# Two scales for the expert weights instead of one, and their halves cut from the third lead step on

## The chip, the cores and the metric

The kernel runs on one core of one Trainium2 chip. The metric is device time in microseconds (us) of one execution; the median of several runs is compared. In the profile PE is TensorE, ACT ScalarE, DVE VectorE, POOL GpSimd and SP SyncE, the queue that issues most transfers; L12 is line 12 of the kernel before.

## The reference

The input x has 64 x 128 = 8192 rows (tokens) of 256 numbers. Two blocks follow each other, each on a layer norm of its input and added to it:

```python
norm_adj = adj * deg_inv_sqrt[:, None] * deg_inv_sqrt[None, :]      # 128 x 128
x = x + norm_adj @ (layernorm(x) @ gnn_weight) + bias               # GNN block
...
logits = xt @ Wg + bg                                               # 8 experts
top_vals, top_idx = jax.lax.top_k(logits, 2)                        # two for each token
h = jax.nn.silu(xt @ w1) * (xt @ w3)                                # w1, w3: 256 x 512
y = y + g[:, None] * (h @ w2)                                       # w2: 512 x 256
```

The reference takes every expert on every token; since the weight g is zero for all but two experts, the kernel computes only those two.

## The kernel before, in words

**Numbers as halves.** The expert products are made in float16 pairs. Every number is scaled by a power of two and cut into a high half (rounded to float16) and a low half (the rest); a product is high x high + high x low + low x high, so each weight block of 128 x 128 is used in three matmuls. The weights have one scale for all eight experts. It comes from the largest squared norm: TensorE multiplies each expert's weights by themselves into one PSUM bank (`square_weights`, L1337), VectorE keeps the diagonals (`take_diagonal`, L1159), TensorE sums them (`sum_diagonal`, L1351), VectorE takes the maximum (`largest`, L1166), ScalarE its root (L713) and VectorE makes powers of two from it (`scales`, L947): `w_scale` for the cutting, `silu_scale`, `up_scale` and `y_scale` to undo it behind the products. An expert has three pieces of 128 x 1024 (W1, W3, W2). ScalarE makes their high halves (`high_weights`, L696) and VectorE the low ones (`low_weights`, L971). The halves lie in the same buffer as the float32 weights, two slots ahead: expert k's halves are written over the float32 weights of expert k - 2, so ScalarE waits for the low halves of that one.

**Lead steps.** The tokens are taken in 16 groups of 512 (4 x 128). Steps 0 to 5 are lead steps (`lead_step`, and `last_lead_step` for step 5), each with one group n: statistics of the next group and its first normalisation (`statistics1`, `inverse(n + 1, 0)`, `normalise1`); adjacency products z on TensorE that ScalarE copies out (`take_z`, L658); GNN products (L1286, L1288); residual and its statistics on VectorE (`residual`, L851); second normalisation on ScalarE (`normalise2`, L676) after a root (L611) and `inverse(n, 1)` (L840, L841); high and low parts of the rows (L685 on ScalarE, L520 on GpSimd); the rows turned on TensorE, copied out (`take_rows`, L666), and the router product (L1320). One or two steps later VectorE takes the two best experts (`route`, from L876) and the places of the tokens in the experts' regions in DRAM (`places`, from L909), and GpSimd scatters the rows there (L548).

**Order of the work.** There is no scheduler: each engine's instruction list is written out by hand, the engines run their lists in strict order, and semaphores join them. In step 4 (`n == PAIRS`, the name `cutting`) the lists also hold the diagonal, maximum, root and scales, the cutting of experts 0 and 1, and the early table. Step 5 cuts experts 2, 3 and 4 and the high halves of 5, and step 6 the rest. In step 5 ScalarE has `take_z(n, 2)`, experts 2 and 3 around `take_z(n, 3)`, root, expert 4, `normalise1(n + 1)`, both `take_rows`, root, expert 5, `normalise2`; VectorE has `route(n - 2)`, two residuals, `low_weights(2)`, statistics, `places`, two residuals, `inverse(n + 1, 0)`, `low_weights(3)`, `low_weights(4)`, `inverse(n, 1)`, `route(n - 1)`.

**Tiles.** A tile is 256 rows of one expert. There are 71, the last four of 128. Steps 6 to 15 do one group and two tiles each, step 16 two tiles, and the rest follows one after another, some in a hardware loop. Which expert a tile has is only known when the tokens are counted. Tables hold it: `located` (L988) writes for a range of tiles the expert (`tile_expert`), the first row in DRAM and the place of the weights. It is called four times: in step 4 (`early_table`, tiles 0 to 4), after step 6 (tiles 5 to 16), after step 12 (17 to 40), and inside the order of the tiles, behind tile 22, for the rest. For each tile SP loads the rows turned (L423); TensorE makes four pairs of up products (L1416); ScalarE applies SiLU (L637, with `silu_scale`) and makes the high half of the hidden activation (L627); VectorE multiplies both sides (L1131, with `up_scale`) and makes the low half (L1117); TensorE makes the down products of the tile before (L1387); VectorE scales y (L1150) by a gate that holds `y_scale` (L1142); GpSimd adds it to the output in DRAM (L562). The first tile waits for the low halves of all eight experts (L1403). `read_meta` (L1093) reads what stands beside the rows, and `take_target` (L1104) waits until an earlier addition is done.

TensorE waits in step 4 for the early table before the router (L1504). SP loads weights in four pairs of experts, the last after step 0.

## Time and profile before

| | us |
|---|---|
| median of 3 runs | 808.77 (806.75 to 809.05) |
| the profiled execution | 803.7 |
| its span, first to last instruction | 801.9 |
| TensorE busy in the span | 718.7 (90%) |
| VectorE busy | 537.8 (67%) |
| ScalarE busy | 415.3 (52%) |
| GpSimd busy | 403.7 (50%) |

The shares are means over a lead part and a tile part that differ. The lead part ends with the first expert product at 128.76 us, in the seventh of the 40 slices of the page. A timeline row gives the start, the busy time, the engine, the line, the operation with what it writes and reads, how many instructions are merged in it, and in brackets the idle time ahead of it and what ended it.

### The profile page before, as it was taken

To read this page: it belongs to the slowest core of one execution; us is meant where nothing else is said; L and a number is where in the kernel's file an instruction comes from. 1 tells how busy PE (TensorE), PEld (TensorE's weight loads), DVE (VectorE), ACT (ScalarE), POOL (GpSimd) and SP (SyncE) were. 2 spreads that over 40 slices of the span, in tenths; PEclk is the share of its full clock that TensorE was granted. 3 is DMA by queue.
4 is the path that set the end of the run, shared out by engine and by line. 5 is a ranking of instruction groups with operands and counts; after the bars stand their busy time and mean duration, and the time that the engine had idled before them with its cause. 6 is when DMAs were issued, how large, how long until landed. Compare 5 with 4: busy or idle time off the path is not lost.

```text
span 801.9 us, 22611 instructions
## 1 busy us (share of the span) xinstructions
PE 718.7 (90%) x6559; PEld 619.7 (77%) x6561; DVE 537.8 (67%) x1946; ACT 415.3 (52%) x1007; POOL 403.7 (50%) x419
## 2 busy tenths in 40 slices
PE   4986455999999999999999999999999999999972
PEld 3875334788887887888788888888888888888962
DVE  4678896778777877687886656556565655656542
ACT  3767793566675766677524434343443434444431
POOL 2267342766676667566665534343443434343332
PEclk9998767899999999999999999999999999999997
DMA  8983152365554656354465555453535445353431
GB/s 283 373 323 109 65 134 74 119 125 128 149 134 96 134 127 140 85 109 102 82 122 129 112 93 75 62 80 57 81 55 78 67 66 75 57 77 56 66 48 20
DMA packets 146562, 87.52 MB, mean 109 GB/s; under 512 B 97585, under 2 KB 138162, under 8 KB 146482
## 3 DMA queue, kind: packets, MB, share of 16 engines
q1 hardware_dynamic: 120306, 50.54, 26.5%
q0 software_dynamic: 26176, 35.94, 24.4%
q8 instruction: 47, 0.77, 0.4%
q14 instruction: 33, 0.27, 0.1%
HBM read 21.88 MB, written 46.47 MB: 85 GB/s over the span
## 4 chain that ended last, share of the span: by engine, by line
DMA 25%; issue 16%; PE 11%; DVE 10%; POOL 4%; ACT 1%; POOLq 1%; DVEq 0%; ACTq 0%
DMA out_dram<-y,target 25%; PE bank L1416 6%; DVE y L1150 5%; POOL out_dram L562 3%; PE bank L1387 3%; PE bank L1288 1%; POOL routed L548 1%; DVE shared L1117 1%; DVE shared L1131 1%; PE bank L1271 1%; PE bank L1320 0%; ACT rows_t L666 0%; DVE stats L832 0%; POOL rows L520 0%; DVE h L851 0%
## 5 line engine op out<-in xcount | busy, mean ns | idle before, releaser
L1416 PE MATMUL bank<-xt,weights 128*128 128x256 f16 (+1 forms) x3408 | 383.1, 271 | 11.1 <-DVE weights L971 9.9
L1416 PEld LDWEIGHTS bank<-xt,weights 128*128 x3408 | 327.5, 98 | 54.3 <-issue 13.1
L562 POOL DMA_INDIRECT out_dram<-y,target x138 | 215.9, 1565 | 270.6 <-DVE y L1150 233.1
L637 ACT ACTIVATE silu<-bank,silu_scale 128x256 f32<-128x256 f32 (+1 forms) x284 | 131.9, 465 | 172.3 <-PE bank L1416 127.7
L1387 PE MATMUL bank<-weights,shared 128*128 x1656 | 192.9, 273 | 4.8 <-DVE shared L1117 1.8
L1387 PEld LDWEIGHTS bank<-weights,shared 128*128 128x128 f16 x1656 | 160.3, 98 | 27.6 <-issue 8.5
L627 ACT CAST shared<-shared 128x256 f16<-128x256 f32 (+1 forms) x284 | 111.8, 394 | 114.9 <-DVE shared L1131 114.6
L548 POOL DMA_INDIRECT routed<-rows,slot_index x128 | 128.4, 1003 | 57.5 <-issue 56.9
L1131 DVE SCALAR_TENSOR_TENSOR shared<-bank,up_scale,silu 128x256 f32<-128x256 f32 (+1 forms) x284 | 129.6, 473 | 22.4 <-ACT silu L637 20.2
L1117 DVE TENSOR_TENSOR shared<-shared 128x256 f16<-128x256 f32 (+1 forms) x284 | 132.9, 468 | 15.7 <-ACT shared L627 3.4
L1110 DVE CAST target<-staged 128x2 uint32<-128x2 int32 (+1 forms) x71 | 12.0, 169 | 136.0 <-DMA out_dram<-y,target 135.9
L1288 PE MATMUL bank<-gw_sb,zt 128*128 128x256 f32 x256 | 77.5, 428 | 0.0
L520 POOL TENSOR_TENSOR rows<-xn,rows 128x256 f16<-128x256 f32 x64 | 47.2, 941 | 57.0 <-ACT rows L685 56.9
L1150 DVE TENSOR_SCALAR y<-bank,gate 128x256 f32<-128x256 f32 x138 | 60.5, 478 | 8.3 <-PE bank L1387 7.9
L1288 PEld LDWEIGHTS bank<-gw_sb,zt 128*128 128x128 f32 x256 | 46.2, 201 | 12.6 <-issue 1.6
L658 ACT COPY zt<-bank 128x256 f32<-128x256 f32 x64 | 23.4, 367 | 45.6 <-PE bank L1271 44.6
L1271 PE MATMUL bank<-adj_t,xn 128*128 128x128 f32 x256 | 40.4, 295 | 6.9 <-ACT xn L619 6.8
L1271 PEld LDWEIGHTS bank<-adj_t,xn 128*128 128x128 f32 x256 | 38.6, 209 | 9.7 <-ACT xn L619 3.7
L851 DVE TENSOR_TENSOR h<-bank,xg 128x256 f32<-128x256 f32 x56 | 22.9, 415 | 27.2 <-PE bank L1288 27.2
L676 ACT ACTIVATE xn<-h,shift,inv_std 128x256 f32<-128x256 f32 x64 | 35.5, 594 | 9.8 <-DVE shift L841 9.8
L1320 PE MATMUL bank<-wg,rows_t 128*128 128x8 f16 x384 | 13.3, 167 | 27.8 <-ACT rows_t L666 20.5
L1320 PEld LDWEIGHTS bank<-wg,rows_t 128*128 128x128 f16 x384 | 11.3, 97 | 31.2 <-ACT rows_t L666 23.4
(166 smaller groups left out, 542.9 us busy)
## 6 DMA issues: line engine op xcount, KB each, us to landing
weights<-in_L_ffn_W_dram SPq DMA_DIRECT2D x24, 512.0 KB, 9.4
out_dram<-h SPq DMA_DIRECT2D x16, 512.0 KB, 3.7
xg<-in_x_dram SPq DMA_DIRECT2D x14, 512.0 KB, 5.3
out_dram<-y,target POOLq DMA_INDIRECT x138
routed<-pad_rows SPq DMA_DIRECT2D x8, 264.0 KB, 3.1
routed<-rows,slot_index POOLq DMA_INDIRECT x128, 2.5
xt<-routed SPq DMA_TRANSPOSE x71
xr<-routed SPq DMA_DIRECT2D x67, 8.0 KB
```

The source lines that it names most:

```text
L520: nc.gpsimd.tensor_tensor(rows16[:, n % ROWS, t, D:2 * D], xn2[:, par, t, :], rows16[:, n % ROWS, t, 0:D], ALU.subtract).then_inc(low_read ...
L548: pool.indirect_dma_start(routed, bass.IndirectOffsetOnAxis(ap=slot_index[:, n % ROWS, k, t:t + 1], axis=0), rows[:, n % ROWS, t, :], None ...
L562: pool.indirect_dma_start(out, bass.IndirectOffsetOnAxis(ap=target[:, par, c:c + 1], axis=0), y[:, par, c, :], None, compute_op=ALU.add).t ...
L627: nc.scalar.copy(hh[:, par, 0, hc, 0:width(i)], hid[:, hc, 0:width(i)]).then_inc(hid_high, 1)
L637: nc.scalar.activation(silu[:, hc % 2, 0:width(i)], bank[hc][:, 0:width(i)], ACT.Silu, scale=silu_scale[:, 0:1]).then_inc(silu_ready, 1)
L1117: nc.vector.tensor_tensor(hh[:, par, 1, hc, s], hid[:, hc, s], hh[:, par, 0, hc, s], ALU.subtract).then_inc(hid_low, 1)
L1131: nc.vector.scalar_tensor_tensor(hid[:, hc, 0:width(i)], bank[hc][:, TILE:TILE + width(i)], up_scale[:, 0:1], silu[:, hc % 2, 0:width(i)], ...
L1150: scaled = nc.vector.tensor_scalar(y[:, par, c, :], y_bank(i, par, c), gate[:, par, c:c + 1], None, ALU.mult)
L1271: mm = nc.tensor.matmul(bank[t % 2][:, c * P:(c + 1) * P], xn[:, par, t, c * P:(c + 1) * P], adj_t[:, :], start=True, stop=True)
L1288: mm = nc.tensor.matmul(o, zt[:, t % 2, c * P:(c + 1) * P], gw_sb[:, c, :], start=False, stop=(c == KC - 1))
L1387: mm = nc.tensor.matmul(y_bank(i, par, c), hh[:, par, a, hc, c * P:(c + 1) * P], halves[:, bass.ds(w + ((4 + b) * PIECE + hc * D), D)], st ...
L1416: mm = nc.tensor.matmul(bank[hc][:, side * TILE:side * TILE + width(i)], halves[:, bass.ds(w + ((2 * side + a) * PIECE + k * HID + hc * P) ...
```

## The change

Experts 0 to 3 get one scale and 4 to 7 another. The scales have two columns. The squares of the first four experts are summed up for themselves, so diagonal, maximum, root and scales come twice, in steps 2 and 4, and TensorE starts the second sum when the first maximum is taken. Each of steps 2, 3 and 4 cuts two experts (0 and 1, 2 and 3, 4 and 5) at the places where step 4 cut two before; step 5 cuts 6 and 7, and step 6 none. Since a tile's expert decides its scale, every `located` also writes three scales for each tile (seven more instructions), and VectorE copies a tile's three scales to `scale_now` one tile ahead; ScalarE and VectorE wait for that copy.

```diff
+        def scale_begun(n):
+            return n // PAIRS_SHARING - 1 if n % PAIRS_SHARING == 0 and 0 < n <= PAIRS else None
...
             def lead_step(n, par):                      # ScalarE
-                cutting = n == PAIRS
+                begun = scale_begun(n)
+                k = PAIR * (n - PAIRS_SHARING)
...
-                if cutting:
-                    act.wait_ge(norm_ready, 1)
+                if begun is not None:
+                    act.wait_ge(norm_ready, begun + 1)
                     nc.scalar.activation(norm[:, 2:3], norm[:, 1:2], ACT.Sqrt).then_inc(root_ready, 1)
                 take_z(n, 3)
-                if cutting:
-                    high_weights(0)
+                if k >= 0:
+                    high_weights(k)
                 normalise1(n + 1, 1 - par)
                 take_z(n + 1, 0)
                 take_z(n + 1, 1)
-                if cutting:
-                    high_weights(1)
+                if k >= 0:
+                    high_weights(k + 1)
...
             def last_lead_step(n, par):                 # ScalarE
                 take_z(n, 2)
-                high_weights(2)
+                high_weights(E - 2)
                 take_z(n, 3)
-                high_weights(3)
                 root(n + 1, 0, stats1_ready, std1_ready)
-                high_weights(4)
                 normalise1(n + 1, 1 - par)
+                high_weights(E - 1)
                 take_rows(n - 1, 0)
                 take_rows(n - 1, 1)
                 root(n, 1, stats2_ready, std2_ready)
-                high_weights(5)
                 normalise2(n, par)
...
             def last_lead_step(n, par):                 # VectorE
                 route(n - 2, par)
                 residual(n, par, range(0, 2))
-                low_weights(2)
                 statistics1(n + 1, 1 - par)
                 places(n - 2, par)
                 residual(n, par, range(2, G))
+                low_weights(E - 2)
                 inverse(n + 1, 0, std1_ready, norm1_ready)
-                low_weights(3)
-                low_weights(4)
                 inverse(n, 1, std2_ready, norm2_ready)
+                low_weights(E - 1)
                 route(n - 1, 1 - par)
...
+            def scales_of_tiles(c0, c1):                # VectorE, in located
+                n = c1 - c0
+                table.mark(nc.vector.tensor_scalar(tile_tmp[:, 0, 0:n], tile_expert[:, c0:c1], float(SHARING), None,
+                                                   ALU.is_lt))
+                for j, of_half in enumerate((silu_scale, up_scale, y_scale)):
+                    table.link(nc.vector.tensor_scalar(tile_tmp[:, 1, 0:n], tile_expert[:, c0:c1], float(SHARING),
+                                                       of_half[:, 1:2], ALU.is_ge, ALU.mult))
+                    table.link(nc.vector.scalar_tensor_tensor(tile_scale[:, c0:c1, j], tile_tmp[:, 0, 0:n], of_half[:, 0:1],
+                                                              tile_tmp[:, 1, 0:n], ALU.mult, ALU.add))
...
+            def take_scale(i, par):
+                nc.vector.tensor_copy(scale_now[:, par, :], tile_scale[:, bass.ds(i, 1), :].rearrange("p n k -> p (n k)")
+                                      ).then_inc(scale_taken, 1)
...
+                if is_first(i):                         # VectorE, tile
+                    take_scale(i, par)
                 read_meta(i, par)
+                if not is_last(i):
+                    take_scale(i + 1, 1 - par)
+                dve.wait_ge(scale_taken, i + 1)
...
+                act.wait_ge(scale_taken, i + 1)         # ScalarE, tile
...
-                if q == 0:                              # TensorE, square_weights
+                if q % PAIRS_SHARING == 0:
+                    if q:
+                        pe.wait_ge(sum_taken, q // PAIRS_SHARING)
                     nc.tensor.matmul(bank[SUM][:, :], ones[:, :], pad_rows[:, 0, 0:D].bitcast(BF16),
                                      start=True, stop=False)
```

In VectorE's `lead_step` the same names stand in place of `cutting`: `take_diagonal`, `largest` and `scales` run where a scale is begun, `low_weights(k)` behind the first two residuals and the places, and `low_weights(k + 1)` at the end; the early table stays in step 4. In step 6 the calls of `high_weights` and `low_weights` are gone. SiLU, the hidden activation and the gate read `scale_now`. (The comments to the right were added here.)

## Rows read from the trace of the kernel before

**Rows 1.** Windows: busy us of each engine, granted clock, DMA share, GB/s

```profile
38.00:52.00 14.00, 11.89 (x132) 10.18 (x131) 9.02 (x49) 9.36 (x22) 8.78 (x15) 1.00 1.07 383
52.00:65.50 13.50, 11.63 (x131) 9.95 (x130) 10.22 (x47) 9.11 (x21) 10.48 (x16) 1.00 0.59 210
65.50:87.30 21.80, 10.94 (x82) 8.69 (x82) 19.18 (x73) 15.15 (x27) 15.62 (x21) 0.69 0.37 117
87.30:109.00 21.70, 11.17 (x80) 8.71 (x79) 19.00 (x52) 17.74 (x23) 10.00 (x14) 0.74 0.42 99
109.00:128.70 19.70, 7.76 (x33) 5.51 (x33) 18.18 (x51) 10.95 (x17) 1.28 (x2) 0.67 0.27 82
400.00:600.00 200.00, 199.39 (x1827) 178.13 (x1825) 125.37 (x420) 81.14 (x228) 89.79 (x66) 1.00 0.53 87
```

**Rows 2.** Waits of TensorE, 128 to 430 us: total, times, longest

```profile
PE bank L1416 <- DVE weights L971: 9.9, 1, 9.9
...
PE bank L1286 <- DVE h L851: 3.6, 2, 1.9
...
PE bank L1416 <- DVE shared L1131: 0.5, 1, 0.5
```

**Rows 3.** Timeline of ScalarE, steps 2 and 4: start, us, instruction

```profile
38.14 0.30 ACT L611 ACTIVATE std<-mean_var,eps 128x4 f32<-128x4 f32 x1
...
65.30 0.30 ACT L611 ACTIVATE std<-mean_var,eps 128x4 f32<-128x4 f32 x1
...
71.04 3.23 ACT L696 ACTIVATE weights<-weights,w_scale 128x1024 f16<-128x1024 f32 x3 [2.17 <-DVEq L964]
...
82.18 2.07 ACT L676 ACTIVATE xn<-h,shift,inv_std 128x256 f32<-128x256 f32 x4 [1.58 <-DVE shift L841]
...
85.96 1.32 ACT L685 CAST rows<-xn 128x256 f16<-128x256 f32 x4
```

**Rows 4.** Timeline of VectorE, steps 4 and 5

```profile
62.44 0.69 DVE L1162 TENSOR_TENSOR silu<-bank,ident 128x512 bf16<-128x512 f32 x1 [0.34 <-PE bank L1346]
64.72 0.25 DVE L876 SCALAR_TENSOR_TENSOR logits<-bank,logit_scale,bg_sb 128x32 f32<-128x32 f32 x1 [1.59 <-PE bank L1320]
...
82.07 3.77 DVE L971 SCALAR_TENSOR_TENSOR weights<-weights,w_scale 128x1024 f16<-128x1024 f32 x3
86.63 0.25 DVE L876 SCALAR_TENSOR_TENSOR logits<-bank,logit_scale,bg_sb 128x32 f32<-128x32 f32 x1 [0.80 <-PE bank L1320]
...
91.57 0.42 DVE L851 TENSOR_TENSOR h<-bank,xg 128x256 f32<-128x256 f32 x1 [1.73 <-PE bank L1288]
...
95.82 1.40 DVE L832 BATCH_NORM_STATS2 stats<-xg 128x6 f32<-128x256 f32 x4
...
101.10 7.33 DVE L971 SCALAR_TENSOR_TENSOR weights<-weights,w_scale 128x1024 f16<-128x1024 f32 x6
```

**Rows 5.** Timelines of ScalarE, TensorE and VectorE, last lead step to first tile

```profile
103.20 1.89 ACT L666 COPY rows_t<-bank 128x1024 f16<-128x1024 f16 x2
...
110.72 0.61 ACT L658 COPY zt<-bank 128x256 f32<-128x256 f32 x2
...
117.75 1.13 PE L1288 MATMUL bank<-gw_sb,zt 128*128 128x256 f32 x4
128.76 6.87 PE L1416 MATMUL bank<-xt,weights 128*128 128x256 f16 x48 [9.87 <-DVE weights L971]
...
132.04 0.48 DVE L1131 SCALAR_TENSOR_TENSOR shared<-bank,up_scale,silu 128x256 f32<-128x256 f32 x1 [2.84 <-ACT silu L637]
...
137.10 0.99 ACT L666 COPY rows_t<-bank 128x1024 f16<-128x1024 f16 x1
```

**Rows 6.** Timeline of VectorE inside the late table

```profile
419.01 0.23 DVE L1036 TENSOR_SCALAR tile_tmp<-tile_tmp,whole 128x30 f32<-128x30 f32 x1
419.28 0.19 DVE L1038 TENSOR_TENSOR tile_expert<-tile_expert,tile_tmp 128x30 f32<-128x30 f32 x1
```

**Rows 7.** Timeline of VectorE, one tile of the tile part

```profile
503.31 0.17 DVE L1110 CAST target<-staged 128x2 uint32<-128x2 int32 x1 [2.80 <-DMA out_dram<-y,target]
```

More of the change, by code:

```diff
@@ L77, in build @@
     PAIRS = E // PAIR
+    SCALES = 2
+    SHARING = E // SCALES
+    PAIRS_SHARING = PAIRS // SCALES
     FREE = 2
@@ L637, in tile @@
                     nc.scalar.activation(silu[:, hc % 2, 0:width(i)], bank[hc][:, 0:width(i)], ACT.Silu,
-                                         scale=silu_scale[:, 0:1]).then_inc(silu_ready, 1)
+                                         scale=scale_now[:, par, 0:1]).then_inc(silu_ready, 1)
                     if hc >= 1:
@@ L687, in high_weights @@
             def high_weights(k):
-                if k == 0:
-                    act.wait_ge(scale_ready, 1)
+                which = k // SHARING
+                if k % SHARING == 0:
+                    act.wait_ge(scale_ready, which + 1)
                 to, source = k * 2 * SLOT, (k + FREE) * SLOT
@@ L697, in high_weights @@
                                          weights[:, source + j * PIECE:source + (j + 1) * PIECE],
-                                         ACT.Identity, scale=w_scale[:, 0:1]).then_inc(w_high, 1)
+                                         ACT.Identity, scale=w_scale[:, which:which + 1]).then_inc(w_high, 1)
             act.wait_ge(consts_ready, 1)
@@ L764, in step @@
                         take_z(n, 1)
-                    if is_first(n, LEAD + 2):
-                        high_weights(6)
-                    else:
+                    if not is_first(n, LEAD + 2):
                         root(n - 1, 1, stats2_ready, std2_ready)
@@ L945, in cut_router, with scales @@
                 dve.wait_ge(wg_ready, 1)
[L947 to L951 removed]
+            one_scale = Steps(dve, scale_step)
+            def scales(h):
+                one = one_scale
+                at = slice(h, h + 1)
+                dve.wait_ge(root_ready, h + 1)
                 powers(one, norm[:, 2:3], low2[:, :], inv2[:, :])
[L954 to L959 removed]
+                nc.vector.tensor_scalar(w_scale[:, at], inv2[:, :], 2.0 ** 12, None, ALU.mult)
+                nc.vector.tensor_scalar(silu_scale[:, at], low2[:, :], 2.0 ** -13 / X_SCALE, None, ALU.mult)
+                nc.vector.tensor_scalar(up_scale[:, at], inv2[:, :], 2.0 ** -9 / X_SCALE, None, ALU.mult)
                 one.link(nc.vector.tensor_tensor(cube2[:, :], low2[:, :], low2[:, :], ALU.mult))
[L962 removed]
+                one.link(nc.vector.scalar_tensor_tensor(y_scale[:, at], cube2[:, :], 2.0 ** -19, low2[:, :],
                                                         ALU.mult, ALU.mult))
@@ L966, in low_weights @@
             def low_weights(k):
-                to, source = k * 2 * SLOT, (k + FREE) * SLOT
+                to, source, which = k * 2 * SLOT, (k + FREE) * SLOT, k // SHARING
                 for j in range(3):
@@ L1141, in tile @@
                 dve.wait_ge(tanh_ready, i + 1)
-                nc.vector.tensor_scalar(gate[:, par, 0:parts(i)], tanh[:, par, 0:parts(i)], 1.0, y_scale[:, 0:1], ALU.add, ALU.mult
+                nc.vector.tensor_scalar(gate[:, par, 0:parts(i)], tanh[:, par, 0:parts(i)], 1.0, scale_now[:, par, 2:3], ALU.add, ALU.mult
                                         ).then_inc(gate_ready, 1)
@@ L1174, in lead_step @@
             def lead_step(n, par):
-                cutting = n == PAIRS
+                begun = scale_begun(n)
+                k = PAIR * (n - PAIRS_SHARING)
                 statistics1(n + 1, 1 - par)
-                if cutting:
-                    take_diagonal()
+                if begun is not None:
+                    take_diagonal(begun)
                 if not is_first(n, 2):
@@ L1183, in lead_step @@
                     wg_largest()
-                if cutting:
-                    largest()
+                if begun is not None:
+                    largest(begun)
                 residual(n, par, range(0, 2))
-                if cutting:
-                    scales()
+                if begun is not None:
+                    scales(begun)
+                if n == PAIRS:
                     dve.wait_ge(counts_ready, 1)
@@ L1192, in lead_step @@
                     places(n - 2, par)
-                if cutting:
-                    low_weights(0)
+                if k >= 0:
+                    low_weights(k)
                 residual(n, par, range(2, G))
-                if cutting:
+                if n == PAIRS:
                     early_table()
@@ L1200, in lead_step @@
                     cut_router()
-                if cutting:
-                    low_weights(1)
+                if k >= 0:
+                    low_weights(k + 1)
             def last_lead_step(n, par):
@@ L1481, in lead_step @@
                 gnn(n, 0)
-                if n == PAIRS:
-                    sum_diagonal()
+                if scale_begun(n) is not None:
+                    sum_diagonal(scale_begun(n))
                 z(n, par, 2)
```

46 lines of the change are left out of this document (18 added, 28 removed).

## The prediction

> **What bounds the kernel now.** I read the windows first, then the waits of TensorE, then the timelines of ScalarE and VectorE in the lead steps. The span has two parts. In the tile part TensorE is full: 199.39 of 200 us between 400 and 600 [rows 1]. So what is late at the first expert tile stays late, and a microsecond of another engine costs only where TensorE waits for it. Before 128.7 us TensorE waits and VectorE and ScalarE lead. In the steps without cutting (2 and 3, some 13.5 us each) VectorE is busy for 9.02 of 14.0 and 10.22 of 13.5 us; in steps 4, 5 and the front of 6, where all eight experts are cut, for 19.18 of 21.8, 19.00 of 21.7 and 18.18 of 19.7 [rows 1]. TensorE's longest wait, 9.9 us, is for the last low half, before the first expert product; then two waits of 3.6 us together for the residual, and 0.5 for a hidden activation [rows 2]. The change seems aimed at 5.0 + 3.3 = 8.3 us of free VectorE in steps 2 and 3.
>
> **What the change does to the lead.** One expert costs ScalarE 3.23 us (three high halves) [rows 3] and VectorE 3.67 (six low ones took 7.33) [rows 4]. Cut are now experts 0, 1 in step 2; 2, 3 in step 3; 4, 5 in step 4; 6, 7 in step 5; none in step 6. In steps 5 and 6 VectorE has 4 x 3.67 = 14.7 us less to do, ScalarE 12.9 less. But a step is a chain that goes back and forth between the two, and both have strict order; so I replay each step with the lengths that the trace shows.
>
> Step 2 becomes a copy of step 4. ScalarE's step 4 goes from 65.30 to 87.28, 21.98 us [rows 3]. In it the second normalisation waited 1.58 us for a shift behind the early table; without a table that is 0.45, so step 2 takes 20.85 us: 38.14 + 20.85 = 59.0, where it ended at about 51.9 (the end of its window [rows 1]): 7.1 later. VectorE's second expert ended at 85.84, 1.4 before ScalarE [rows 4]: here at 57.6, and the next statistics (1.9, the four at 95.82 and their aggregates) end at 59.5.
>
> Step 3: routing starts at 59.5. Without norm and scales ScalarE has its fourth z some 3.3 us later (routing's start 64.72 to the high half at 71.04 is 6.3, of which the norm chain is about 3) [rows 3, 4]. From the high half to the second normalisation are 11.14 us, 10.0 without the table's 1.13 [rows 3]: it starts at 72.8. With it VectorE starts the low halves of expert 3, to 76.5; statistics 1.9; the diagonal 0.69 [rows 4]: routing of step 4 starts at 79.2 (before: 64.72 [rows 4]), 14.4 later.
>
> Step 4 has two experts as before, from routing to routing 86.63 - 64.72 = 21.9 us [rows 4], and the seven table instructions, 1.7 us (below), which stand ahead of the shift that ScalarE waits for, so on the path: routing of step 5 starts at 102.8.
>
> Step 5 decides. From routing to the second residual's statistics are 5.6 us (86.63 to 92.2), from there through statistics, places, residual and inverse 5.3 (95.82 to 101.10) [rows 4]. Now expert 6's low halves (3.67) stand before that inverse: it is done at 102.8 + 14.6 = 117.4. ScalarE had nothing to do until then; only now follow normalisation 2.0, high halves of expert 7 3.2, the turned rows 1.9 and the square root 0.3: 124.9 [rows 3, 5]. VectorE's next instruction is the inverse that needs this root, so it stands idle for 7.5 us with expert 7's low halves and routing queued behind. Then shift 0.4, normalisation 2.0: ScalarE takes z of step 6 at 127.3, not 110.72 [rows 5]: 16.6 later. The GNN products of step 6 follow as before, the last one ending at 118.9 + 16.6 = 135.5 [rows 5]. Before, TensorE then stood waiting until 128.76; now it begins there: **6.7 us later, not earlier**. VectorE, with expert 7 (to 129.0), routing, two residuals (133.2), the 5.3 us as above and about 1.0 for the tile's small operations and two copies, has its first hidden activation at 139.6, before at 132.04 [rows 5]. TensorE is ahead by then, which wins back some 0.5: the rows turned after that tile are taken at 144.2, before at 137.10 [rows 5]: **7.1**. Whoever counts VectorE alone finds the same: added in the lead are a diagonal, a maximum, scales and the table part, about 4.9 us, and the free time taken in steps 2 and 3 is given back in step 5.
>
> The moved halves are put past no instruction of SP or POOL: SP issues in the same order, and its loads for tile 0 (behind the residual of step 5, near 113, and the table) have landed well before 135; POOL's scatters get later but stay inside longer steps (busy 8.78 of 14.0 in step 2 [rows 1]). TensorE's new wait for the first maximum (behind it the router of step 1) is over at about 41.5 when TensorE gets there after 50; the zero product and the diagonal's sum are two instructions in its idle time, nil; if that cover were gone, under 1 us.
>
> TensorE's clock: it was granted 0.69 to 0.74 in the steps that cut, 1.00 in those that didn't [rows 1]. Steps 2 and 3 will now fall too. That can add 0 to 4 us (two steps whose four-product groups double); against it the first 48 products, 6.87 us after the long wait [rows 5], may run warm and give 0 to 1.5 back. I set both to nil together.
>
> **Tables.** Seven instructions more in each of four. A linked one with a scale per partition takes 0.27 us from start to start (419.01 to 419.28) [rows 6]: 6 x 0.27 plus 0.1 = 1.7. The first is counted above. The other three stand on VectorE just where TensorE already waits for VectorE, in steps 7 and 13 (the 3.6 us) and at tile 23 (the 0.5) [rows 2]: 3 x 1.7 = **5.1**, none hidden. Bounds 0 and 5.5. The rows show 0.17 to 0.23 us for instructions of this size, and the gap to the next comes on top. The Trainium skill, VectorE: DVE Perf Modes, section The TRN2 errata, gives a measured fixed term of about 150 cycles at 0.96 GHz, an estimate of 0.156 us; the three tables would then be 3.3 and the sum 10.4. The trace's length from start to start is greater.
>
> **Scale of a tile.** One copy (0.17, as the cast of two elements at 503.31 [rows 7]) and a wait that is long fulfilled, per tile. In the tile part VectorE stands idle 2.80 us a tile for an accumulation in DRAM [rows 7], so 71 copies are hidden; without that cover they would cost 71 x 0.2 = 14. ScalarE's wait before the first SiLU holds back the casts queued behind it until VectorE reaches the tile (139.0), which is in the 7.1.
>
> **Sum.** 7.1 + 5.1 = 12.2 us on a span of 801.9. The profiled execution took 803.7, so 815.9; the median of the runs is 808.77, 5.1 above that execution, so 821.0. A measurement of this kernel can tell about 0.3% (2.4 us) from no change.
>
> **Rivals.**
> A, faster: the moved halves fill VectorE's gaps wherever they are, as the change means them to. Besides the 8.3 us of steps 2 and 3 there are 2.6, 2.7 and 1.5 us free in the next windows [rows 1] and about 2.8 at the first tile: 17.9, less 4.9 of new work, a lead 13 us shorter; with 5.1 for tables 808.8 - 7.9 = 801. It needs the inverse of step 5 not to wait for ScalarE: it decides at a lead end before about 121 instead of 135. For it: both engines have that room. Against: the order in the queues. The Trainium skill, Perfetto Trace Analysis, section Optimization Strategy, says that regimes with different bounds may gain from being interleaved; that is this rival, and the idle time in the windows agrees with it as far as it goes. Chance 0.08.
> B, no change: only the 8.3 us are filled, less 4.9: 3.4 won, 5.1 lost in tables: 810.5. Chance 0.08.
> C, the lead comes out even, and the tables alone cost: 813.9. Chance 0.14.
> D, slower still: steps 3 to 5 run at the low clock throughout (4) and the longer waits of steps 7 and 13 bring it down there (2): 827. Chance 0.14.
> E, the change does not do what it says: the scale of a tile is not there ahead of time and every tile waits for its copy, 71 x 0.2 = 14 more: 835. Chance 0.02.
> The forecast, with 815 to 825 as its own range: 0.54.
>
> From these: slower 0.54 + 0.14 + 0.14 + 0.02 = 0.84, same 0.08, faster 0.08. The range leaves out A, E and the far part of D: 809.5 to 827.5.
>
> **What would show it.** Right: ScalarE's high halves at about 44, 50, 63, 69, 86, 92, 106 and 120 us; a VectorE wait of some 7 us before the reciprocal of step 5; first expert product near 135.5 with no wait for a low half; waits of TensorE for the residual of some 3.5 us each in steps 7 and 13 (together 3.6 before), about 2.2 at tile 23. Wrong: a first expert product before 128, steps 2 and 3 under 17 us each, or those two waits unchanged.

## The result and the profile after

The changed kernel takes 819.95 us (median of 4 runs, 817.91 to 822.98), the kernel before 808.40 (4 runs): a ratio of 1.0149, with a 95% interval of 1.0113 to 1.0185. It is slower by 12 us; 821.0 had been forecast. The profiled execution of the changed kernel took 819.48 us, span 817.6.

Waits of TensorE from 128 to 450 us in the changed kernel (as [rows 2]):

```profile
PE bank L1313 <- DVE h L858: 6.5, 2, 3.6
PE bank L1445 <- DVE shared L1162: 2.5, 1, 2.5
PE bank L1329 <- POOL rows L530: 2.4, 3, 1.0
```

The 9.9 us for a low half is gone. The two waits for the residual have grown from 3.6 to 6.5 us, the one at tile 23 from 0.5 to 2.5.

Timeline of TensorE in the changed kernel, from step 5 to the first expert product:

```profile
125.13 0.48 PE L1347 MATMUL bank<-wg,rows_t 128*128 128x8 f16 x12 [11.56 <-ACT rows_t L677]
...
135.82 1.13 PE L1315 MATMUL bank<-gw_sb,zt 128*128 128x256 f32 x4
136.79 5.40 PE L1445 MATMUL bank<-xt,weights 128*128 128x256 f16 x48
```

Timeline of VectorE in the same stretch:

```profile
115.03 3.64 DVE L980 SCALAR_TENSOR_TENSOR weights<-weights,w_scale 128x1024 f16<-128x1024 f32 x3
118.59 0.17 DVE L847 RECIPROCAL inv_std<-std 128x4 f32<-128x4 f32 x1
118.79 0.16 DVE L848 SCALAR_TENSOR_TENSOR shift<-mean_var,inv_std 128x4 f32<-128x4 f32 x1
126.21 0.18 DVE L847 RECIPROCAL inv_std<-std 128x4 f32<-128x4 f32 x1 [7.26 <-ACT std L621]
...
140.40 0.48 DVE L1162 SCALAR_TENSOR_TENSOR shared<-bank,scale_now,silu 128x256 f32<-128x256 f32 x1
```

And of ScalarE, the first normalisation and the root between which that wait lies:

```profile
118.99 2.07 ACT L629 ACTIVATE xn<-xg,shift,inv_std 128x256 f32<-128x256 f32 x4 [6.52 <-DVE shift L848]
120.97 3.21 ACT L708 ACTIVATE weights<-weights,w_scale 128x1024 f16<-128x1024 f32 x3
...
125.88 0.30 ACT L621 ACTIVATE std<-mean_var,eps 128x4 f32<-128x4 f32 x1
```

TensorE no longer waits for weights, and yet its first expert product starts at 136.79 instead of 128.76 [rows 5]. Low halves of expert 6 (3.64 us) stand ahead of a reciprocal for which ScalarE waits 6.52 us in all; then ScalarE makes expert 7's high halves ahead of a root for which VectorE waits 7.26 us, and TensorE 11.56 us for the rows behind them. Each engine is idle while the other does, among other things, work that nobody needs yet.

How the distance to the profiled execution of before grows is read from the start of the gate instruction of each tile (L1173, before L1142), after minus before, in us:

```
tile                   0     1     2     3    13    14    22    23    24    70
changed kernel      +7.1  +7.2  +8.7  +9.3  +8.9 +11.6 +11.8 +13.7 +14.9 +15.1
kernel before again +2.0    ...               +1.9  +1.9  +1.9  +1.9  +3.5  +2.3
```

7.1 us are lost in the lead, most of the rest in steps 7 and 13 and at tile 23, where the tables are written; from tile 24 on TensorE is full and little changes. The second line is another execution of the kernel before (below). The rise at step 7 is not the table's alone: the two traces without tables of scales and copies (numbers 3 and 11 below) rise there as well, from +5.1 at tile 0 to +6.9 at tile 3 and from +5.2 to +7.1, behind a wait of 1.8 us for GpSimd's rows that the changed kernel, which gets there later, does not meet.

### The profile page after: what moved, and what is told of

It reads as the page before. It is cut to its first block, busy times and chain, and to the rows that moved or that the text cites. A ratio compares the mean times of both kernels' runs of the same rounds, so it can differ in the third digit from the quotient of the medians.

```text
span 817.6 us, 22797 instructions
## 1 busy us (share of the span) xinstructions
PE 726.3 (89%) x6559; PEld 623.9 (76%) x6563; DVE 551.3 (67%) x2055; ACT 414.2 (51%) x1008; POOL 409.2 (50%) x419
## 4 chain that ended last, share of the span: by engine, by line
DMA 27%; PE 20%; issue 19%; DVE 17%; POOL 6%; ACT 6%; SPq 3%; POOLq 1%; DVEq 0%; ACTq 0%
DMA out_dram<-y,target 25%; PE bank L1445 7%; DVE y L1181 5%; PE bank L1315 5%; PE bank L1416 4%; POOL out_dram L572 3%; POOL routed L558 2%; SPq L404 2%; PE bank L1298 2%; ACT rows_t L677 2%; ACT weights L708 2%; DVE shared L1143 2%; DMA out_dram<-h 1%; DVE h L858 1%; DVE stats L839 1%
## 5 line engine op out<-in xcount | busy, mean ns | idle before, releaser
L648 ACT ACTIVATE silu<-bank,scale_now 128x256 f32<-128x256 f32 (+1 forms) x284 | 131.9, 464 | 132.5 <-PE bank L1445 127.4
L558 POOL DMA_INDIRECT routed<-rows,slot_index x128 | 133.0, 1039 | 63.8 <-issue 62.9
L1162 DVE SCALAR_TENSOR_TENSOR shared<-bank,scale_now,silu 128x256 f32<-128x256 f32 (+1 forms) x284 | 129.1, 472 | 17.9 <-ACT silu L648 14.7
L1136 DVE CAST target<-staged 128x2 uint32<-128x2 int32 (+1 forms) x71 | 12.2, 172 | 132.4 <-DMA out_dram<-y,target 132.3
L1315 PE MATMUL bank<-gw_sb,zt 128*128 128x256 f32 x256 | 83.2, 453 | 0.0
L1315 PEld LDWEIGHTS bank<-gw_sb,zt 128*128 128x128 f32 x256 | 49.2, 214 | 14.0 <-issue 2.9
L1298 PEld LDWEIGHTS bank<-adj_t,xn 128*128 128x128 f32 x256 | 40.8, 219 | 14.1 <-ACT xn L629 7.5
L1298 PE MATMUL bank<-adj_t,xn 128*128 128x128 f32 x256 | 42.5, 306 | 10.0 <-ACT xn L629 9.8
```

Source lines behind the costliest of these rows:

```text
L558: pool.indirect_dma_start(routed, bass.IndirectOffsetOnAxis(ap=slot_index[:, n % ROWS, k, t:t + 1], axis=0), rows[:, n % ROWS, t, :], None ...
L648: nc.scalar.activation(silu[:, hc % 2, 0:width(i)], bank[hc][:, 0:width(i)], ACT.Silu, scale=scale_now[:, par, 0:1]).then_inc(silu_ready, 1)
L1162: nc.vector.scalar_tensor_tensor(hid[:, hc, 0:width(i)], bank[hc][:, TILE:TILE + width(i)], scale_now[:, par, 1:2], silu[:, hc % 2, 0:widt ...
L1298: mm = nc.tensor.matmul(bank[t % 2][:, c * P:(c + 1) * P], xn[:, par, t, c * P:(c + 1) * P], adj_t[:, :], start=True, stop=True)
L1315: mm = nc.tensor.matmul(o, zt[:, t % 2, c * P:(c + 1) * P], gw_sb[:, c, :], start=False, stop=(c == KC - 1))
```

## The experiments

All ratios are to the kernel before on the same chip, 5 rounds each unless said.

**1. Tables alone.** The kernel before with the seven operations in each table and the copy for each tile, both branches with the one scale.

```diff
+                scales_of_tiles(c0, c1)                 # in located
+                take_scale(i + 1, 1 - par)              # in tile; users read scale_now
```

> The kernel before with the seven table instructions in each of the four tables and the copy per tile, all with the one scale; the cutting stays in steps 4 to 6. Theory (tables cost where TensorE waits for VectorE, a lead of its own kind costs the rest): 1.7 us in step 4, whose end VectorE sets, plus 3 x 1.7 to 2.3 us at the three later tables: 6.8 to 8.6 us over the kernel before, waits of TensorE for the residual of about 3.4 us each in steps 7 and 13 and about 2.3 us at tile 23. Rival (tables are hidden, the whole loss is the lead): within 1 us of before. Rival (the copy per tile is on the path): 14 us more, 22.

Measured: 818.43 us, ratio 1.0112 (1.0086 to 1.0139), +9.0 us, a little above the 6.8 to 8.6 expected. Waits of TensorE, 128 to 450 us:

```profile
PE bank L1442 <- DVE weights L975: 9.9, 1, 9.9
...
PE bank L1312 <- DVE h L855: 6.6, 2, 3.6
PE bank L1442 <- DVE shared L1157: 2.5, 1, 2.5
```

The first product is at 131.89. The old wait for a low half stays 9.9, and the later waits are those of the changed kernel. So the tables make these, and they cost by themselves most of the result.

**2. Copies alone.** The same with a table filled once instead of the tables' operations.

> The kernel before with only the copy per tile and ScalarE's wait for it; the table of scales is filled once in step 4 for all tiles by three instructions. Theory: the copies are hidden, the three instructions cost 0.8 us on VectorE in step 4: 0 to 1 us over before. Rival (copies on the path): about 14 us over before.

Measured: 808.94 us, ratio 1.0000 (0.9978 to 1.0022). 71 copies and the waits for them cost nothing that can be seen (the interval is 1.8 us to either side). The first product is at 132.2, so in the order of before the early table's seven operations aren't seen to cost anything either (131.89 with them).

**3. Lead alone.** The changed kernel without tables and copies; all tiles read the first scale, so the scale of experts 4 to 7 is left out behind the products.

```diff
-                scales_of_tiles(c0, c1)
-                act.wait_ge(scale_taken, i + 1)
-                                         scale=scale_now[:, par, 0:1]).then_inc(silu_ready, 1)
+                                         scale=silu_scale[:, 0:1]).then_inc(silu_ready, 1)
```

> The changed kernel without tables of scales and without copies: every tile takes the scale of the first four experts (experts 4 to 7 are not given a scale of their own behind the products). Only the new place of the cutting is left. Theory: the first expert product comes about 6.3 us later than before (8.0 in the changed kernel, less 1.7 of the early table): 5 to 6.5 us over before. Rival (the lead is even, tables cost all): 0. Rival (the lead won, tables and copies ate it): 3 to 8 us under before.

Measured: 810.71 us (12 runs, 806.68 to 814.37), ratio 1.0028 (1.0004 to 1.0052), +2.3 us: less than the 5 to 6.5 expected, and more than the nothing of the rival. The wait of 7.26 us before the reciprocal is there unchanged. The first expert product is at 134.8 us, 2.0 earlier than with tables: about the early table's price. The profiled execution was the slowest of the 12, 814.37.

**4. The last lead step in another order.** The changed kernel; ScalarE takes both roots, the normalisations and the rows ahead of expert 7's high halves, VectorE both reciprocals ahead of expert 6's low halves.

```diff
                 root(n + 1, 0, stats1_ready, std1_ready)
-                normalise1(n + 1, 1 - par)
-                high_weights(E - 1)
                 take_rows(n - 1, 0)
-                take_rows(n - 1, 1)
                 root(n, 1, stats2_ready, std2_ready)
+                normalise1(n + 1, 1 - par)
+                take_rows(n - 1, 1)
                 normalise2(n, par)
+                high_weights(E - 1)
...
-                low_weights(E - 2)
                 inverse(n + 1, 0, std1_ready, norm1_ready)
                 inverse(n, 1, std2_ready, norm2_ready)
+                low_weights(E - 2)
```

> The changed kernel with another order in the last lead step alone: VectorE makes both inverses ahead of the low halves of expert 6, ScalarE takes the root of the second norm right after the first half of the rows and cuts expert 7 last. Theory (the 7.3 us that VectorE stands idle before the reciprocal of step 5 are what gives the moved work back): that wait falls under 1 us, some 2.4 us of it come back as a wait for expert 7's high halves, and the first expert product is 4 to 5 us earlier than in the changed kernel: 7 to 8 us over before instead of 11.5. Rival (VectorE's added work sets the lead, not the order): no gain, 11 to 12 us over before.

Measured: 816.49 us, ratio 1.0078 (1.0049 to 1.0107), +6.3 us: 5.7 less than the change by the two ratios, with the same work, and a little better than the 7 to 8 expected. The first product is at 132.3, 4.5 earlier. Timeline of VectorE:

```profile
114.89 0.14 DVE L847 RECIPROCAL inv_std<-std 128x4 f32<-128x4 f32 x1
...
115.34 0.18 DVE L847 RECIPROCAL inv_std<-std 128x4 f32<-128x4 f32 x1
...
115.63 3.67 DVE L980 SCALAR_TENSOR_TENSOR weights<-weights,w_scale 128x1024 f16<-128x1024 f32 x3
...
121.29 3.68 DVE L980 SCALAR_TENSOR_TENSOR weights<-weights,w_scale 128x1024 f16<-128x1024 f32 x3 [1.98 <-ACT weights L708]
```

The 7.26 us have become 1.98, now for the high halves. Up to step 5 the two traces keep together (expert 6's high halves start at 107.67 here, at 107.80 in the changed kernel), so the 4.5 us arise in step 5: they are what the order of its queues cost. The other 3.5 of the 8.0 us by which the lead ends later than in the first trace of before remain.

**5. The kernel before once more,** for a second trace of it (one execution).

> The kernel before once more, for a second trace of it. Theory (its first trace shows an uncommonly good execution, with the full clock in steps 2 and 3, and the lead of a common one is 2 to 4 us longer): granted clock under 1.00 in one of those steps and a first expert product at 130 to 133 us. Rival (the lead is the same in every execution): 128.8 us and 1.00.

Measured: 806.37 us, first product at 130.6. A window of it, columns as in [rows 1]:

```profile
38.00:52.00 14.00, 13.00 (x129) 10.82 (x129) 8.77 (x45) 8.61 (x20) 8.31 (x14) 0.88 1.07 383
```

The first trace has a clock of 1.00 here [rows 1]. The same program was granted the half clock (1.2 GHz) for part of a step that the first execution did at 2.4 GHz throughout; the experiments with tables alone and copies alone have 0.87 in the step after it (52.0 to 65.5) for 1.00 before, and their first products stand at 131.9 and 132.2. Number 12, whose steps 0 to 3 are also those of before, has 0.87 there too and its first product at 131.3. Of these five traces only the first has full clock in both steps.

**6. Scales made for each tile.** Two small VectorE operations in each tile in place of the tables' 28 and the copies.

```diff
-                scales_of_tiles(c0, c1)
...
-                nc.vector.tensor_copy(scale_now[:, par, :], ...)
+                nc.vector.scalar_tensor_tensor(scale_now[:, par, :], scale_diff[:, :], in_second[:, par:par + 1],
+                                               scales_of[:, :, 0], ALU.mult, ALU.add).then_inc(scale_taken, 1)
+            def find_half(i, par):
+                nc.vector.tensor_scalar(in_second[:, par:par + 1], tile_expert[:, bass.ds(i, 1)], float(SHARING), None,
+                                        ALU.is_ge).then_inc(half_known, 1)
```

> The changed kernel with no tables of scales: each tile's three scales are made one tile ahead from its expert by two small VectorE instructions (in the second four or not; difference times that plus the first scale). Theory (tables cost 9.0 with what they bring, the new place of the cutting 2.3, the copies nothing): 2 to 4 us over before, waits of TensorE in steps 7, 13 and at tile 23 as before. Rival (small work per tile costs): 8 us or more over before.

Measured: 815.68 us, ratio 1.0091 (1.0067 to 1.0115), +7.4 us. It gains 4.6 over the change but stays well above lead alone, and above the 2 to 4 us expected. GpSimd's timeline has no gap over 0.6 us from 143.61 to the end of the low parts (171.4): two groups' scatters of 8 and two additions stand ahead of the low parts that TensorE needs. Its end:

```profile
164.04 0.96 POOL L559 DMA_INDIRECT routed<-rows,slot_index  x1 [0.30 <-issue]
165.30 1.62 POOL L573 DMA_INDIRECT out_dram<-y,target  x1 [0.30 <-ACT rows L697]
167.23 1.58 POOL L573 DMA_INDIRECT out_dram<-y,target  x1 [0.30 <-issue]
168.23 3.15 POOL L531 TENSOR_TENSOR rows<-xn,rows 128x256 f16<-128x256 f32 x4
```

So behind the first tile, where VectorE's tables no longer hold TensorE up, GpSimd's queue does (170.28 and 171.44 us). TensorE meets the same wait with lead alone, so it doesn't explain the 5 us between these two. Right behind it, at 174.67, this kernel has a wait of 2.22 us for rows that VectorE copies out (L878), where lead alone has 0.46; but the two traces differ by only 1.1 us at tile 70 (+11.0 and +9.9), so the 5 us between the medians stay open.

**7. Numbers 4 and 6 together.**

> The same with the order of the last lead step as in order5. Theory (order and tables add up: 12.0 less 5.7 less 9.0): 2 to 4 us under before. Rival (with the order mended VectorE's sum sets the lead and only part is left): 0 to 2 us over before.

Measured: 809.39 us, ratio 1.0016 (1.0000 to 1.0033), +1.3 us: the order of the last lead step is worth 6.1 us here, as in number 4. The 2 to 4 us under the kernel before were missed, since number 6 itself had come out higher than expected; the time is the rival's.

**8. Steps 2 to 4 ordered too.** On top of 7, ScalarE takes the second root ahead of the second expert's high halves and the rows right behind them, VectorE the second reciprocal ahead of the early table.

```diff
+                root(n, 1, stats2_ready, std2_ready)
                 if k >= 0:
                     high_weights(k + 1)
-                root(n, 1, stats2_ready, std2_ready)
+                    take_rows(n - 1, 0)
+                    take_rows(n - 1, 1)
...
+                inverse(n, 1, std2_ready, norm2_ready)
                 if n == PAIRS:
                     early_table()
-                inverse(n, 1, std2_ready, norm2_ready)
```

> The same, and in steps 2 to 4 ScalarE takes the root of the second norm ahead of the second expert's high halves and the turned rows right behind them, and VectorE makes that inverse ahead of the early table. Theory (the lead is a chain between two ordered queues; the 4.1 us that ScalarE waits behind the table in step 4, and some 1.5 us a step in steps 2 and 3, are order, not work): 3 to 6 us less than in the run before, so 5 to 10 us under the kernel before; first expert product before 127 us. Rival (VectorE is full by then): under 1 us won.

Measured: 802.61 us, ratio 0.9934 (0.9911 to 0.9958), 5.3 us under the kernel before and 6.6 less than number 7, by the two ratios. The first product is at 124.59.

**9. Tables' scales put off.** The changed kernel, with the scale part of each table made later: between the reciprocals of step 5, in the midst of the first tile of steps 7 and 13, behind tile 26.

```diff
-                scales_of_tiles(c0, c1)                 # in located
...
+                scales_of_tiles(0, EARLY)               # last lead step, before inverse(n, 1)
...
+                    tile(*early(n, par, 0), midway=scales_then, before_y=lambda: take_rows(n - 1))
...
+                                    INTERLEAVED + 4: lambda: scales_of_tiles(MID, NT)})
```

> The changed kernel with the scale part of its tables (six or seven linked VectorE operations, 1.69 us) made at another place of VectorE's order: the early table's between the two reciprocals of the last lead step, those of the middle tables in the midst of the first tile of their step, the late one's behind tile 26. The work is the same, only what queues behind it differs. Theory (the tables cost what they hold up: TensorE waits for h or the shared values behind them, and then runs on at half clock): most of the tables' +9.0 us goes, the time is about +5 us over the kernel before (3.5 to 7), the waits of steps 7 and 13 fall below 1.5 us, and the marks rise by under 1 us at tiles 14 and 23. Rival 1 (VectorE is full in these steps, so 1.7 us of work costs the same wherever it stands): +10 to +13 us, the waits only move. Rival 2 (GpSimd's queue is next behind the first tile, as with the scales made per tile): about +7.5, with waits for GpSimd's rows of 2 us or more around 175 us.

Measured: 813.51 us (10 runs), ratio 1.0060 (1.0037 to 1.0082), +4.9 us. The same 28 operations cost 7 us less. Part of it is gained in the lead, where the early table's seven have moved too: the mark of tile 0 is +4.0 for +7.1, though 1.2 of these 3.1 us are there already at step 3's high halves (64.03 for 65.28), ahead of any table. Waits of TensorE, 128 to 450 us:

```profile
PE bank L1332 <- POOL rows L530: 3.1, 4, 1.0
PE bank L1448 <- DVE shared L1161: 1.0, 1, 1.0
PE bank L1350 <- DVE rows_t L877: 0.9, 2, 0.5
```

Its waits for the residual are 3.4 us (2 times, longest 2.0), as before the change. The first of them is 1.41, the second 2.02, where under 1.5 had been expected of both. At tiles 14 and 23 the marks no longer rise (+4.7, +4.3 at 13 and 14, +7.0 at 22 and 23), but some of the cost comes elsewhere: +5.5 at tile 15, +6.5 at tile 21.

**10. Orders of 8 with tables put off as in 9.**

> The kernel with all the reordered lead steps, but with the scales in tables at the places of tables_deferred, in place of two small operations in each tile. Theory: the lead's gain of some 5 us stays, and the small operations of the tiles are gone: 6 to 10 us under the kernel before. Rival (the small operations in the tiles cost nothing, and a table's run of operations still holds something up): 3 to 5 us under it or less, no better than the one with scales per tile.

Measured: 802.53 us (800.76 to 803.34), ratio 0.9930 (0.9906 to 0.9955), 5.7 us under the kernel before. That is number 8's time, though the tables' operations are back in and the small ones gone; the 6 to 10 us hoped for were missed. TensorE and its first tile:

```profile
120.92 0.28 PE L1318 MATMUL bank<-bias,ones 3*128 3x256 bf16 x1
...
123.37 5.40 PE L1450 MATMUL bank<-xt,weights 128*128 128x256 f16 x48
128.79 0.61 PE L1334 MATMUL bank<-ident,rows 128*128 128x128 f16 x8
130.32 0.62 PE L1334 MATMUL bank<-ident,rows 128*128 128x128 f16 x8 [0.93 <-POOL rows L530]
```

**11. Lead alone, a second trace** (one execution).

> The same kernel as lead_only, for a second trace. If the differences of some us between traces of one kernel come from the clock that each execution was granted in the lead and the first tiles, this one shows other marks than the first (first expert product 132 to 135, marks at tile 70 between +2 and +8 instead of +9.9), with the differences in stretches where the granted clock differs. If the first trace was typical, its marks come again within 1 us.

Measured: 812.29 us; the marks are +5.2 at tile 0 (first trace +5.1), +6.6 at 13 (+7.0), +8.2 at 70 (+9.9), the first product at 134.9 (134.8). The lead repeats within 0.1 us; behind tile 14 the two part by up to 1.7. So the lead end of lead alone came twice; with both traces on executions above the median (810.71), neither shows what the median has less.

**12. The same orders without the change.** The kernel before, one scale, with its steps 4 and 5 ordered as in 8.

```diff
                 root(n + 1, 0, stats1_ready, std1_ready)
-                high_weights(4)
-                normalise1(n + 1, 1 - par)
                 take_rows(n - 1, 0)
-                take_rows(n - 1, 1)
                 root(n, 1, stats2_ready, std2_ready)
-                high_weights(5)
+                normalise1(n + 1, 1 - par)
+                take_rows(n - 1, 1)
                 normalise2(n, par)
+                high_weights(4)
+                high_weights(5)
```

> The kernel before, one scale for all experts, with its fourth and last lead steps ordered in the same way: in the fourth ScalarE takes the second root ahead of the high half of expert 1 and the rows behind that half, VectorE the second reciprocal ahead of the early table; in the last ScalarE does both roots, the normalisations and the rows ahead of the high halves of experts 4 and 5, and VectorE both reciprocals ahead of the low halves of experts 3 and 4. It asks what the order alone is worth without the two scales. Theory 1 (halves that were spread over steps 2 and 3 are what leaves room in the last two lead steps; here the 9.9 us wait for the halves of expert 0 and later ones stays, since their work is as long as before): same as the kernel before within 2 us, or slower. Theory 2 (the order gives the gain by itself, since roots, reciprocals and rows no longer queue behind halves): 4 to 6 us under it, with the first expert product at 125 to 128 us, and then the change buys nothing that the order doesn't.

Measured: 807.30 us (12 runs), ratio 0.9990 (0.9963 to 1.0017): no difference. The first product is at 131.26. Waits of TensorE, 100 to 450 us:

```profile
PE bank L1322 <- ACT rows_t L666: 12.1, 11, 4.8
PE bank L1418 <- DVE weights L973: 9.9, 1, 9.9
PE bank L1288 <- ACT zt L658: 6.1, 1, 6.1
```

The 9.9 us for the last low half is still there: with all eight experts cut in steps 4 to 6 the halves themselves are late, and this order doesn't help. Two scales, the new orders and the tables' scales moved out of TensorE's way are worth 5 to 6 us together (numbers 8 and 10); the orders alone gain nothing, and the early cutting alone, in its old order, costs 2.3 us (number 3).

## Why the prediction was right

**The chain of the lead held.** High halves were forecast at 44, 50, 63, 69, 86, 92, 106 and 120 us; they start at 44.28, 50.44, 65.28, 70.89, 86.80, 92.42, 107.80 and 120.97. The largest miss is 2.3 us, at the first of step 3, and no more than 1.9 of it is left later. That step was cut too short: routing to high half was put at 3.3 us, and took 5.6 (59.65 to 65.28); by the next routing 1.45 us of it were left (80.65 for 79.2). VectorE's wait was forecast at 7.5 and is 7.26; the first product at 135.5, it is 136.79; the first hidden activation at 139.6, it is 140.40; the rows behind the first tile at 144.2, they are taken at 144.17. The mark of tile 0 is +7.1, the forecast's number. The forecast waits for the residual, some 3.5 us each, are 2.89 and 3.60; at tile 23 it is 2.46 for 2.2. That the order of step 5 makes the late lead end for the larger part was shown by number 4, which gives back 4.5 us of the lead without touching the work.

**The clock.** It fell in the new cutting steps, as rival D said: 0.89 and 0.85 between 38 and 59 and 59 and 78 us, where the first trace of before had 1.00 and 0.89.

```profile
38.00:59.00 21.00, 13.70 (x131) 11.38 (x132) 16.68 (x56) 15.36 (x28) 12.64 (x17) 0.89 0.95 340
59.00:78.00 19.00, 13.70 (x114) 11.23 (x114) 14.00 (x48) 13.65 (x24) 11.75 (x15) 0.85 0.21 72
```

The first product was 1.3 us later than forecast, and the first 48 products took 5.40 us instead of 6.87 [rows 5], 1.5 less. "Both to nil together" came out, which is luck as much as reckoning, since both had only bounds (0 to 4, 0 to 1.5).

**The tables were mis-sized in the traces.** 3 x 1.7 = 5.1 was the term. The seven operations run from 159.87 to 161.56 us, 1.69 us, as forecast from [rows 6]:

```profile
159.87 0.17 DVE L1022 TENSOR_SCALAR tile_tmp<-tile_expert 128x12 f32<-128x12 f32 x1
159.95 0.23 DVE L1025 TENSOR_SCALAR tile_tmp<-tile_expert,silu_scale 128x12 f32<-128x12 f32 x1
160.21 0.24 DVE L1027 SCALAR_TENSOR_TENSOR tile_scale<-tile_tmp,silu_scale 128x12 f32<-128x12 f32 x1
...
161.56 0.17 DVE L1014 SCALAR_TENSOR_TENSOR tile_row<-tile_expert,tile_tmp 128x12 int32<-128x12 f32 x1
```

From start to start that is 0.24 us for one operation. The Trainium skill's fixed term (VectorE: DVE Perf Modes, section The TRN2 errata), by which the three tables would have been 3.3 us by the prediction's estimate, is near the 0.17 us that an operation with constant operands takes here, but it is not the distance from one linked operation to the next. The waits grew by 2.9 (residual) and 1.9 (tile 23), 4.8 us. But the marks rose by 2.1, 2.7 and 1.9 at the three tables, 6.7, which is above the bound of 5.5 as well. Most of the rest is clock. Timeline of TensorE in step 13 of the changed kernel, behind its longest wait:

```profile
322.04 0.37 PE L1313 MATMUL bank<-bias,ones 3*128 3x256 bf16 x1 [3.60 <-DVE h L858]
322.34 2.08 PE L1315 MATMUL bank<-gw_sb,zt 128*128 128x256 f32 x4
324.35 0.39 PE L1313 MATMUL bank<-bias,ones 3*128 3x256 bf16 x1
324.67 2.08 PE L1315 MATMUL bank<-gw_sb,zt 128*128 128x256 f32 x4
```

and with the scales put off (number 9), at the same place:

```profile
316.19 0.27 PE L1316 MATMUL bank<-bias,ones 3*128 3x256 bf16 x1 [2.02 <-DVE h L858]
316.39 1.13 PE L1318 MATMUL bank<-gw_sb,zt 128*128 128x256 f32 x4
317.45 0.28 PE L1316 MATMUL bank<-bias,ones 3*128 3x256 bf16 x1
317.66 1.13 PE L1318 MATMUL bank<-gw_sb,zt 128*128 128x256 f32 x4
```

Four products take 2.08 us at the half clock (granted 0.50, 1.2 GHz) and 1.13 at full (1.00, 2.4 GHz). Behind the wait of 3.60 us both groups run at the lower level, behind the one of 2.02 neither does. The kernel before lost one group there:

```profile
311.43 0.26 PE L1286 MATMUL bank<-bias,ones 3*128 3x256 bf16 x1 [1.91 <-DVE h L851]
311.63 1.13 PE L1288 MATMUL bank<-gw_sb,zt 128*128 128x256 f32 x4
312.69 0.39 PE L1286 MATMUL bank<-bias,ones 3*128 3x256 bf16 x1
313.01 2.07 PE L1288 MATMUL bank<-gw_sb,zt 128*128 128x256 f32 x4
```

So the changed kernel loses 0.95 us more here; in step 7 the two groups take 1.72 and 2.03 against 1.40 and 2.08, 0.3 more. Of the 1.9 us between marks and waits 1.2 is found so, and 0.6 more in two short waits behind step 7's products (0.20 for the picks, 0.42 that the profile puts down to issue). How much a wait costs behind itself isn't fixed by its length, though: at this place of step 13, eleven of the fourteen traces have a wait of 1.90 to 2.03 us, and behind it three lose nothing, seven all or most of the second group (one of them part of the first as well), and one both groups (2.08 and 2.08, number 8). The three with a wait of 3.60 to 3.64 us (the changed kernel, numbers 1 and 4) lose both each time. Rival D's second mechanism ("the longer waits of steps 7 and 13 bring it down there") was at work, at somewhat less than its price of 2 us. It belonged in the sum. The 6.7 us are counted from the kernel before. Counted from lead alone (first trace), the marks rise by 0.4 in step 7, by 2.6 in step 13 and by 1.9 at tile 23: the table of step 7 hides for the most part behind GpSimd's rows, and "none hidden" was too strong there.

**Two errors cancelled in the last step.** Against its own trace the sum was 12.2 us; the profiled executions lie 819.48 - 803.7 = 15.8 apart. The missing 3.6 are 1.6 at the tables (6.7 for 5.1), 1.2 between tiles 23 and 24, where the kernel before run again loses 1.6 as well, and 0.8 in small amounts, most of it behind the last tile's mark (15.1 there, 15.8 for the whole). Then I added the 5.1 us by which the median of before stood above its profiled execution as if the change kept them. It doesn't: that execution had full clock in steps 2 and 3, others of the same kernel lose some 2 us there (first product at 130.6), and the changed kernel's profiled execution lies 0.5 under its median. 3.6 too little and 4.6 too much make 821.0 against 819.95. That these cancelled was luck: the number was better than its last step.

**The parts in medians.** I had lead 5.4 without the early table and tables 6.8 with it. The medians give +2.3 for lead alone, +9.0 for tables and 0.0 for copies, in sum 11.3 against 12.0: the total was right, its split was not. The lead's smaller number would fit the same cause (argued, not shown): a median of before already holds losses in steps 2 and 3 that the changed kernel has anyway. The tables' larger one would fit the clock behind longer waits, but the one trace of tables alone is of its fastest run (813.31 for a median of 818.43), so where the last 2 us go was not seen.

**The rivals.** A (faster, 801) needed the inverse of step 5 not to wait for ScalarE and a lead end near 121. Numbers 8 and 10 come near its time by reordering, 802.6 and 802.5 us, but not by its terms: their leads end at 124.59 and 123.37, 4.2 and 5.4 us earlier than in the first trace of before instead of 13, and their tables don't hold TensorE up (3.2 us of waits for the residual in each, for 6.5 in the changed kernel). The Trainium skill says that interleaving such regimes may pay (Perfetto Trace Analysis, section Optimization Strategy); those two runs agree, the change in its own order, 12 us slower, does not. B falls with the result and with numbers 1 and 3 (tables +9.0, and no gain from the lead alone), E with number 2. C (lead even, tables alone) is nearer than I gave it: in medians the lead costs 2.3 us and the tables 9.0. But the lead end isn't even: it comes 7.1 to 8.0 us later than in the first trace of before, 6.2 later than in the second.

## What to carry to other kernels

Moving work into idle time helps only if, at its new place, nothing that another engine waits for stands behind it in the same queue: write the two queues of such a chain side by side and put what the other engine needs first. Work of 1.7 us in front of a result that TensorE waits for costs its length and, where the clock falls behind the longer wait, a part of the products' time again; the same tables' work put off cost 2.6 us over the lead alone, where it had cost 9.7 (part of the difference is the early table's, in the lead). When a time is forecast from one trace, the gap between that execution and the median is not a constant to add: ask which of its losses the change would have anyway.

## What the runs showed of the hardware

One program gets different clocks in the same stretch of a part with gaps: the kernel before was granted 1.00 and 0.88 between 38 and 52 us in two executions, with the first expert product at 128.76 and 130.6. Its runs beside the experiments spread from 804.42 to 815.45 us with nothing changed; among 12 runs of lead alone (806.68 to 814.37), the five with a mean granted clock of 0.961 or 0.962 took 806.68 to 809.36, the five with 0.955 to 0.957 took 810.73 to 814.37. The clock behind a wait differs in the same way: behind waits of 1.96 to 1.98 us at one place of step 13 the two groups of four products took 1.13 and 1.13 us in one kernel (number 7), 1.68 and 2.06 in another (number 3) and 2.08 and 2.08 in a third (number 8). Such differences are as large as what a part of this change costs, so a part was read from 5 rounds and from waits and marks, not from one time.
